# Plain fp32 convolution products for the last channel, and extra TensorE products into an unused bank near the end

### Which function is being tuned?

```
def layer_norm_attention(msa, pair):        # 64 channels as rows of the MSA
    q, k, v = msa @ Wq + bq, msa @ Wk + bk, msa @ Wv + bv     # 8 heads of 32
    attn = softmax(q k^T / sqrt(32) + pair @ Wpb + bpb)
    return layernorm(msa + (attn @ v) @ Wo + bo) * gamma + beta

def conv(x, hx, hy, bias):                  # once for each of three layers
    k = einsum('ijk,imk->ijmk', hx, hy)     # one filter a channel: hx outer hy
    y = irfft2(rfft2(x, 512) * rfft2(k, 512))[:256, :256]     # causal in both directions
    return y + x * bias[:, None, None]
```

### What was edited?

For the last channel alone, both products of each layer become plain fp32 products: one of 256 columns for the first 128 rows of the contraction and one of 128 columns for the second, in each half of the output. The high and low parts that nobody reads any more (of the Toeplitz matrices, the image and U) aren't made for that channel, and U is copied once, as 512 columns of fp32. Besides, ahead of each convolution product from the last layer of the channel before on, PE is given products of the projection weights (fp32r, 256 columns) into S_bank0: four, five or seven, none ahead of the last channel's first product.

```diff
--- before.py
+++ after.py
@@ -105,6 +105,7 @@
         X1 = sb("X1", [P, B, D])
         X = sb("X", [P, B, D])
         U = sb("U", [P, L])
+        U_last = sb("U_last", [P, B, L])
         US = sb("US", [P, 2, L], f32r)
         OUT = sb("OUT", [P, B, D])
         TP = sb("TP", [P, LAYERS, 2, L])
@@ -175,9 +176,9 @@
 
             return not isinstance(channel, int) or 0 <= channel < N
 
-        def begins(channel, first):
-
-            return exists(channel) and not (isinstance(channel, int) and channel < first)
+        def is_last(channel):
+
+            return isinstance(channel, int) and channel == N - 1
 
         def begins(channel, first):
 
@@ -203,6 +204,15 @@
             if not (isinstance(value, int) and value <= 0):
                 eng.wait_ge(s, value)
                 eng.sem_inc(idle, 1)
+
+        def plain_product(psum, block0, block1, tile, signal):
+
+            for m in range(B):
+                nc.tensor.matmul(psum[:, m * L:(m + 1) * L], block0[:, m * P:(m + 1) * P], tile[:, ::-1],
+                                 start=True, stop=False)
+                last = nc.tensor.matmul(psum[:, m * L + P:(m + 1) * L], block1[:, m * P:(m + 1) * P],
+                                        tile[:, :P - 1:-1], start=False, stop=True)
+            last.then_inc(signal, 1)
 
         def split_product(psum, high, low, block1, tiles, tile1, low_sem, low_value, signal):
 
@@ -481,9 +491,17 @@
                 pe.wait_ge(v_ready, k)
                 project_T(A_bank[0], 1, k_done)
 
+            def keep_busy(products):
+
+                for _ in range(products):
+                    nc.tensor.matmul(S_bank[0][:, 0:D], WS[:, 0, 0, 0, 0:P], WS[:, 1, 0, 0, :], start=True, stop=True)
+
             def conv(m, layer, side):
                 if not exists(m):
                     return
+                if isinstance(m, int) and 6 * m + 2 * layer >= 6 * (N - 2) + 4:
+                    pe.wait_ge(max_done, 16 * N)
+                    keep_busy(4 if m == N - 2 else 0 if layer + side == 0 else 5 if side else 7)
                 if side == 0:
                     pe.wait_ge(toep_loaded[layer], 16 * m + 16)
                     if layer == 0:
@@ -495,6 +513,10 @@
 
                         last_q = 4 * m + 14
                         pe.wait_ge(qks_step, min(last_q, 4 * N) if isinstance(m, int) else last_q)
+                    if is_last(m):
+                        src = X if layer else X1
+                        plain_product(C_bank[0], src[:, 0, :], src[:, 1, :], TP[:, layer, 0, :], c_done)
+                        return
                     pe.wait_ge(xs_high, 3 * m + (layer + 1))
                     pe.wait_ge(txs_step[layer], 2 * m + 2)
                     split_product(C_bank[0], XS[:, 0, :], XS[:, 1, :], (X if layer else X1)[:, 1, :],
@@ -503,6 +525,9 @@
                     pe.wait_ge(u_ready, 3 * m + (layer + 1))
                     if layer == 0:
                         wait(pe, x_ready, 3 * m)
+                    if is_last(m):
+                        plain_product(C_bank[1], U_last[:, 0, :], U_last[:, 1, :], TP[:, layer, 1, :], c_done)
+                        return
                     pe.wait_ge(tys_step[layer], 2 * m + 2)
                     split_product(C_bank[1], US[:, 0, :], US[:, 1, :], U,
                                   TYS[:, layer, :, :], TP[:, layer, 1, :], u_low, 3 * m + (layer + 1), c_done)
@@ -644,14 +669,14 @@
                                      bias=bcol_sb[:, 2, q:q + 1]).then_inc(ao_high, 1)
 
             def toeplitz_x_high(m, layer):
-                if not exists(m):
+                if not exists(m) or is_last(m):
                     return
                 act.wait_ge(toep_loaded[layer], 16 * m + 16)
                 nc.scalar.copy(TXS[:, layer, 0, :], TP[:, layer, 0, :]).then_inc(txs_step[layer], 1)
 
             def x_high(m, layer):
 
-                if not exists(m):
+                if not exists(m) or is_last(m):
                     return
                 if layer == 0:
                     act.wait_ge(x1_ready, 2 * m + 2)
@@ -663,6 +688,9 @@
                 if not exists(m):
                     return
                 act.wait_ge(c_done, 6 * m + (2 * layer + 1))
+                if is_last(m):
+                    nc.scalar.copy(U_last[:, :, :].rearrange("p k l -> p (k l)"), C_bank[0][:, :]).then_inc(u_ready, 1)
+                    return
                 nc.scalar.copy(US[:, 0, :], C_bank[0][:, 0:L])
                 nc.scalar.copy(U[:, :], C_bank[0][:, L:2 * L]).then_inc(u_ready, 1)
 
```

### What does the profiler show before the change?

The page is one execution under the profiler, slowest core; times in us unless marked ns, Lnnn a source line. Parts: engine busy times, 40 slices in busy tenths (PEclk is TensorE's granted clock), DMA queues, the critical chain, the costliest instruction groups (busy, mean ns, idle before and its releaser), DMA issues.

```text
span 1415.0 us, 47934 instructions
## 1 busy us (share of the span) xinstructions
PE 1360.7 (96%) x12464; PEld 1242.1 (88%) x12464; DVE 1205.4 (85%) x4322; ACT 1170.3 (83%) x3719; POOL 1130.5 (80%) x1925
## 2 busy tenths in 40 slices
PE   5868999999999999999999999999999999999996
PEld 2337999999999999999999999999999999999985
DVE  4316999999999999999999999999999999999983
ACT  2447888888888888888888888888888888888882
POOL 0016888898889888898889888988889888988883
PEclk8989999999999999999999999999999999999998
DMA  9997788888888889889888988988988888888863
GB/s 352 418 348 161 170 182 182 187 180 185 180 195 173 188 183 188 179 187 182 185 186 178 185 181 189 175 189 182 188 178 185 182 186 180 185 177 187 180 139 53
DMA packets 185910, 271.94 MB, mean 192 GB/s; under 512 B 23840, under 2 KB 124064, under 8 KB 181792
## 3 DMA queue, kind: packets, MB, share of 16 engines
q1 hardware_dynamic: 185456, 271.08, 85.9%
q10 hardware_dynamic: 432, 0.59, 0.1%
HBM read 119.99 MB, written 17.37 MB: 97 GB/s over the span
## 4 chain that ended last, share of the span: by engine, by line
PE 87%; DMA 5%; SPq 2%; POOL 2%; DVE 2%; issue 2%; ACT 1%; POOLq 0%; DVEq 0%; ACTq 0%
PE C_bank L211 19%; PE T_bank L439 15%; PE C_bank L216 11%; PE S_bank L415 9%; PE A_bank L454 8%; PE A_bank L427 6%; PE A_bank L466 6%; PE C_bank L232 6%; PE A_bank L232 6%; DMA pair_sb<-in_pairT 3%; SPq L243 2%; POOL PR L960 1%; PE T_bank L370 1%; DMA TP<-filters_dram 1%; DMA STACK<-QKS 1%
## 5 line engine op out<-in xcount | busy, mean ns | idle before, releaser
L960 POOL TENSOR_SCALAR PR<-PR,inv_sum 128x256 f32<-128x256 f32 x1024 | 511.7, 516 | 53.4 <-DVE inv_sum L811 49.8
L622 ACT ACTIVATE PR<-PR,neg_max 128x256 f32<-128x256 f32 x1024 | 511.1, 505 | 16.9 <-DVE neg_max L802 11.6
L802 DVE CUSTOM_DVE_ANT_0 PR<-S_bank,PB 128x256 f32<-128x256 f32 x1024 | 380.7, 417 | 79.8 <-PE S_bank L415 74.4
L439 PE MATMUL T_bank<-ident_sb,PR 128*128 128x128 f32 x2048 | 268.9, 273 | 4.9 <-POOL PR L960 2.1
L211 PE MATMUL C_bank<-TXS,XS 128*128 128x256 f32 x1152 | 262.8, 317 | 8.6 <-ACT XS L660 6.1
L211 PE MATMUL C_bank<-TYS,US 128*128 128x256 f32 x1152 | 255.9, 312 | 3.2 <-ACT U L667 2.9
L439 PEld LDWEIGHTS T_bank<-ident_sb,PR 128*128 128x128 f32 x2048 | 228.2, 140 | 9.5 <-POOL PR L960 6.1
L636 ACT COPY PT<-T_bank 128x512 f32<-128x512 f32 x384 | 213.2, 590 | 23.1 <-PE T_bank L439 23.0
L415 PE MATMUL S_bank<-STACK 128*128 128x256 f32 x1024 | 194.1, 302 | 3.9 <-DMA STACK<-QKS 2.3
L622 ACT ACTIVATION_READ_ACCUMULATOR PR<-PR,neg_max 128x1 f32 x1024 | 197.6, 193 | 0.0
L211 PEld LDWEIGHTS C_bank<-TXS,XS 128*128 128x128 f32 x1152 | 176.7, 191 | 11.2 <-issue 10.1
(11 more groups left out here) (69 smaller groups left out, 2762.0 us busy)
## 6 DMA issues: line engine op xcount, KB each, us to landing
STACK<-QKS SPq DMA_DIRECT2D x1024, 128.0 KB, 2.4
TP<-filters_dram SPq DMA_DIRECT2D x192, 256.0 KB, 5.0
pair_sb<-in_pairT SPq DMA_DIRECT2D x32, 1024.0 KB, 8.8
XT<-in_xT SPq DMA_DIRECT2D x64, 256.0 KB, 5.5
XR<-in_x SPq DMA_DIRECT2D x64, 256.0 KB, 4.7
out<-OUT SPq DMA_DIRECT2D x64, 256.0 KB, 4.9
W<-in_w SPq DMA_DIRECT2D x4, 256.0 KB, 9.8
filters_dram<-taps ACTq DMA_DIRECT2D x3, 192.0 KB, 9.8
```

The lines of the kernel that those rows point to most:

```text
L439: last = nc.tensor.transpose(T_bank[h % 2][:, j * L + b * P:j * L + (b + 1) * P], PR[:, h, b, j * P:(j + 1) * P], ident_sb[:, :])
L622: nc.scalar.activation(PR[:, h, b, :], PR[:, h, b, :], ACT.Exp, bias=neg_max[:, h, b:b + 1], scale=-1.0, accum_out=row_sum[:, h, b:b + 1]) ...
L802: nc.vector.tensor_tensor_reduce(out=PR[:, h, b, :], in0=S_bank[h % 2][:, b * L:(b + 1) * L], in1=PB[:, h, b, :], scale=-1.0, scalar=3.0e3 ...
L960: nc.gpsimd.tensor_scalar(PR[:, h, b, :], PR[:, h, b, :], inv_sum[:, h, b:b + 1], 1.0, ALU.mult, ALU.mult).then_inc(norm_done, 1)
```

### How fast was the old version?

| | |
|---|---|
| median of three runs (lowest, highest) | 1419.81 us (1415.48, 1424.09) |
| profiled execution, its own time | 1416.8 us |
| profiled execution, span | 1415.0 us |
| PE busy | 1360.7 us, 96% of the span |
| DVE, ACT, POOL busy | 85%, 83%, 80% |
| mean granted TensorE clock | 0.986 |
| PE in the last of 40 slices of the span | six tenths, against nine and more in the slices before it |

### Did it help?

About level: a run takes 0.41% less time than it did.

The changed kernel takes 1414.74 us (median of 22 runs) against 1419.9 us for the kernel before (22 runs): ratio 0.9959, 95% interval 0.9944 to 0.9973, about 5 us less. One execution of the kernel before, at 3451.47 us, is left out of the ratio as a slow one. The two profiled executions do not show the gain in their spans, 1415.0 us before and 1415.3 after, because what lies ahead of the end, the pair bias and the loop over the channels, in which nothing was changed, took 4.3 us longer in the second. So the end has to be measured from an event inside it. One that every kernel here has is GpSimd's last inverse deviation (rstd), that of channel 63; the one ahead of it, of channel 62, lies 15.79 to 15.83 us earlier in every trace of this study, so nothing differs before it.

The account below looks back on a forecast made before the run. The prediction took the kernel's end as one dependent chain, slowed by a low PE clock. Its terms, -3.3 - 1.3 + 1.0 + 0.2 = -3.4 us, gave 1416.4 us, range 1411.5 to 1421.0.

Parts of the forecast that it names:

- The clock stays up if PE is given work in the gaps: End of the kernel: products into the unused bank fill PE's gaps, clock stays 1.00, saving 3.3 us.
- the rival that it falls all the same: Last channel: clock falls despite fillers, longer products and slow fillers give about 1422 us; slower had chance 0.03.
- Where the clock falls, and so how many products are slow: Last channel: granted clock 0.50 from 1401.91 us, three products at 2.55 us instead of 1.46.
- the clock term: Last channel's chain: three products save 1.09 us each if the clock stays at 1.00, 3.3 us in all.
- The plain products' account: Last channel's products, images and fillers: -1.3, +1.0 and +0.2 us, -0.1 in all.
- the cast and issue that go: Behind the image, layers 1 and 2: cast of 0.41 and issue of 0.25 us vanish, 1.3 us saved.
- longer products: Last channel's six products: plain fp32 takes 0.16 us more each than split fp32r, 1.0 us lost.
- fillers that overrun the image: Behind the image: seven fillers take 0.84 us against a gap of 0.78, 0.1 lost twice, 0.2 us.
- first and third terms: Gaps behind the image: -1.3 us for cast and issue gone, +0.2 us for filler overrun.
- the one copy of 512 columns for U: Between a layer's two products: the copy stays near 0.7 us, with five fillers fitting beneath it.
- The estimate of 0.44 us for 256 fp32 columns: Plain product on PE: 0.44 us from 0.22 for 128 columns, against 0.36 for three fp32r products replaced.
- The splits that go on VectorE and GpSimd ended nothing: Last channel: the splits that vanish on VectorE and GpSimd end nothing; no term in the sum.

### Why was the prediction right, and where it was off?

**The main cause.** The kernel became faster because TensorE's clock no longer falls from 2.4 to 1.2 GHz (granted clock 1.00 and 0.50) in the chain of products that ends the program. From the last inverse deviation of GpSimd (for channel 63, the last) to the end of the span, the "end stretch", the kernel before took 24.55 us in one trace and 27.98 in a second; the changed kernel took 20.56 and 20.55. With the filling products alone, the last channel's work as before, it was 21.28, at a clock of 1.00 to the last image: of the 3.99 and 7.42 us, the clock is 3.27 and 6.70, and the plain products are the other 0.72. Timed, the fillers alone gave a ratio of 0.9962 (0.9939 to 0.9986) and the whole change 0.9959 (0.9944 to 0.9973).

**Direction right, size within its range.** The prediction said 3.4 us faster, 1416.4 us; it was 1414.74, within its range of 1411.5 to 1421.0, and 5.2 us below the median before. The change is clear of noise; whether it is more than half a per cent, to which the prediction gave 0.12, the interval leaves open.

**The clock stays up if PE is given work in the gaps: right.** In all four traces with fillers ahead of the last layer of channel 62, the channel before the last, the clock is 1.00 through the last image, so the rival that it falls all the same, with about 1422 us, did not come. In the four traces without these fillers it fell each time. The prediction counted three slow products and 1.09 us saved on each, 3.3 in all; the fillers alone gave 24.55 - 21.28 = 3.27 against the first trace of the kernel before, the one that the count was read from. In the 5.03 us before the fall of that trace PE was busy for 2.82; in the last channel with the fillers alone it was busy 11.87 of 13.63 us, and with plain products and no fillers 7.82 of 11.67, and the clock stayed in both stretches. The Trainium skill says in "TensorE: Matmul & The Clock Gate", section "What's actually happening", that the gate is set by how busy PE has been recently. These stretches agree with it in kind; the next step shows that PE's work as the traces show it doesn't foretell every fall.

**Where the clock falls, and so how many products are slow: this step failed.** The prediction read from one trace that the clock falls in the second layer of the last channel and counted three slow products. In the second trace of the same kernel it fell already in the last layer of channel 62, after a pause of PE of 1.70 us, came back by 1408 us, and fell again ahead of the last channel's second layer, one product earlier than in the first trace. Four products more ran at the low clock, one of them in part, and together they cost 3.43 us more: 2.39 up to the end of the last channel's first product (1401.01 to 1408.04, 7.03 us against 4.64), 1.04 behind it. The first trace had a pause of 1.71 us at the same place and no fall. So the clock term is not one figure: 3.3 us in one execution and 6.7 in the other. That can be why the medians differ by more than the prediction's sum, but it isn't shown: how often each comes was not counted, two traces cannot tell, and the second is of a long execution (1429.69 us, against a median of 1419.9).

**The plain products' account: about even predicted, 0.7 us of gain measured.** The prediction set -1.3 us for the cast and issue that go, +1.0 for longer products and +0.2 for fillers that overrun the image, -0.1 in all. Against the kernel with the fillers alone, the whole change took 0.72 us off. The gap behind the image went from 1.44 us to 0.85 and 0.90, together 1.13 less, and the prediction's first and third terms together said 1.1: right. The longer product was right too, where PE starts it from a wait: 1.62 us against 1.47 in the kernel with fillers alone. But the last channel's first product follows another without a wait and got shorter, 1.35 against 1.51 us from the end of the product ahead of it; so the six products cost about 0.6 and not 1.0 (5 x 0.15 - 0.16). And the one copy of 512 columns for U, said to stay, took its gap from 0.70 to 0.63, three times. The parts add up: -1.13 + 0.6 - 0.2 = -0.7. The estimate of 0.44 us for 256 fp32 columns held, 0.43 in the trace. The Trainium skill puts a true fp32 product at four passes through the array ("FP8 and Floating Point Precision", section "TensorE Precision Notes"). The trace agrees roughly, with 0.43 us against 0.12 for the same columns in fp32r, 3.6 times.

**Fillers overrun little: right.** Seven fillers end 0.03 us after the image in the first trace of the changed kernel. From the first image of the last channel to its last one it is 9.41 us with plain products and fillers, and 9.41 with plain products and none, both at a clock of 1.00.

**What each part does for the clock.** With plain products and no fillers the clock fell in the last layer of channel 62 in both traces, end stretch 23.33 and 23.32 us, 2.77 us over the whole change; it came back at the end of the last channel's first plain product and held from there on. With the four fillers ahead of each product of channel 62's last layer, plain products and none in channel 63, the clock held throughout: 20.82 us, in one trace. So in these traces either the fillers or the plain products were enough to hold it within the last channel. What the plain products alone don't cover is the pause ahead of them, in channel 62, while PE waits 1.70 us for the image and its high part; four fillers cut it to 1.24 us. The fillers in the last channel were not shown to be needed once the products are plain. Fillers ahead of channel 62's last layer alone, with the split products of the last channel kept, were not tried.

**The splits that go on VectorE and GpSimd ended nothing: right.** With the fillers alone they are all in place, and none of them stands in the chain of waits of the last channel; the fillers alone already gave 3.27 of 3.99 us.

### What carries over to other kernels?

Where a pipelined kernel drains into one dependent chain, read the granted clock of that chain, not the mean over the program (0.986 here): nearly half of a product's time can be the clock (2.55 us against 1.46 here), and spare products into a free bank, sized to the wait that they sit in, bought it back here at next to no cost. Look one stage ahead of where the clock is seen low, since the fall can come in the stage before, and trace the kernel twice, since the place of the fall can change. When the variation of an unchanged loop is larger than the effect, compare the traces from an event just ahead of the change to the end.

### What did the runs show of the hardware that was not expected?

- The same program with the same pause of PE, 1.71 and 1.70 us at the same place, kept its clock in one execution and lost it in the other; that fall cost 2.39 us, and the clock fell a second time after it had come back.
- In the first trace of the kernel before, the clock fell in the last channel's second layer, after PE had stood still for 1.46 and 0.70 us between products; it had been busy for 2.82 of the 5.03 us before.
- The end repeats within 0.01 us between executions at an equal clock (20.56 and 20.55), while the place where it begins moves: by 5.81 us between the two traces of the changed kernel, whose spans differ by 5.8, and by 9.47 between the two of the kernel before, whose spans differ by 12.9.
